# Attention inputs and routing in groups of four pairs, with router logits as columns of the output projection

### What is the reference?

```python
x = x + xattn(layernorm(x), ctx, ctx, mask)       # 16 heads, softmax, output projection Wo
t = layernorm(x)                                  # the FFN's input
logits = t @ Wr + br                              # 8 experts
gate, idx = max(softmax(logits)), argmax(logits)
xn = layernorm(t) * ln_g + ln_b
h = relu(xn @ W1[idx] + b1[idx])                  # 128 -> 512
x = x + (h @ W2[idx] + b2[idx]) * gate            # 512 -> 128
```

### What does the change do?

Projections, normalization scalings, residuals and routing are now done (statistics and key blocks stay per pair, residuals go by two) once for four pairs (GP = 4), with 512-column projections and with routing instructions that cover four pairs each; which step does what is fixed by `unit_at` and `group_at`. All inputs have buffers of their own in SBUF, and a third layout of x (transposed) is loaded.

```diff
+GP = 4
+NG = NP // GP
+NU = NG
+UR = 4
+FIRST, LAST = -10, NP + 11
...
+def unit_at(step, lag):
+
+    u, rest = divmod(step - lag - GP + 1, GP)
+    return u if rest == 0 and 0 <= u < NU else None
+
+
+def group_at(step, lead):
+
+    g, rest = divmod(step + lead, GP)
+    return g if rest == 0 and 0 <= g < NG else None
...
+        XT = sb("XT", [P, T])
+        C = sb("C", [P, T])
...
+        Kb = sb("Kb", [P, 3, 4, P])
+        VB = sb("VB", [P, 3, 2 * GP, H // 2, 2, DK + 1])
...
+        psPV = ps[:, 6, 0:H * (DK + 1)]
+        psO = ps[:, 6, 0:2 * OW].rearrange("p (k c) -> p k c", c=OW)
+        psR = ps[:, 6, 0:GP * E]
...
+            load_x(0)
+            sp.dma_start(Wa[:], wa).then_inc(s_wa, 16)
+            load_c(0)
+            for g in (1, 2):
+                load_x(g)
+                load_c(g)
+            load_t(0)
+            load_x(3)
+            load_c(3)
             sp.wait_ge(s_empty, 2)
             sp.dma_start(rows[E * T:E * T + P, :], empty[:]).then_inc(s_last, 16)
-            fill(0)
-            load(-1, 0)
-            load(-1, 1)
-            for j in range(0, A1):
+            for g in range(4, NG):
+                for j in range(4):
+                    fill(4 * (g - 4) + j)
+                load_x(g)
+                load_c(g)
+                load_t(g - 3)
+            for g in range(NG - 3, NG):
+                load_t(g)
+            for e in range(E):
+                fill(16 + 2 * e)
+                fill(17 + 2 * e)
+                sp.dma_start(WA[:, e:e + 1, :], wpk[e:e + 1].rearrange("e p n -> p e n")).then_inc(s_we, 16)
```

GpSimd raises the variances of four pairs to the power -0.5 in one instruction, and writes the token numbers:

```diff
+                if (u := unit_at(i, 7)) is not None:
+                    pool.wait_ge(s_ve2, 2 * u + 2)
+                    g.tensor_tensor(out=row[:, u % UR, :, OW + 3:RT], in0=ve2[:, u % 2, :, :],
+                                    in1=half[:, None, :].to_broadcast([P, GP, 2]), op=ALU.pow).then_inc(s_rs2, 1)
+                    g.iota(row[:, u % UR, :, OW + 1:OW + 2].bitcast(I32), pattern=[[P, GP], [0, 1]], base=GP * P * u,
+                           channel_multiplier=1).then_inc(s_tok, 1)
```

ScalarE now does the first normalization's scaling, and copies values and transposed attention outputs four pairs at a time:

```diff
+                if (u := unit_at(i, 4)) is not None:
+                    act.wait_ge(filled[6], nth("onT", u))
+                    if u >= 1:
+                        act.wait_ge(filled[6], nth("o1", u - 1))
+                    a.activation(OT[:], ps[:, 6, :], ACT.Copy).then_inc(freed[6], 1)
...
+                        src = ps[64 * h2:64 * h2 + 64, 7, :].rearrange("k (b j d) -> k b j d", b=2 * GP, d=DK)
+                        last = a.activation(VB[64 * h2:64 * h2 + 64, gr % 3, :, :, h2, 0:DK], src, ACT.Copy)
+                    last.then_inc(freed[7], 1)
...
+                for k in range(GP):
+                    if (gr := group_at(i, 7 - k)) is not None:
+                        act.wait_ge(s_nm1, gr + 1)
+                        if gr >= 2:
+                            act.wait_ge(filled[7], nth("xnT", gr - 2))
+                        a.activation(xn[:, gr % 2, k, :], X[:, GP * gr + k, :], ACT.Identity, bias=nm1[:, gr % 2, k:k + 1],
+                                     scale=rs1[:, gr % 2, k:k + 1]).then_inc(s_xn, 1)
```

On VectorE the residual is added for two pairs at a time, with the eight logit columns beside it:

```diff
+            def residual(u, m):
+                dve.wait_ge(filled[6], nth(f"o{m}", u))
+                dve.wait_ge(s_xb, u + 1)
+                wait(dve, s_bo, 2 if u == m == 0 else 0)
+                if m == 0 and u >= UR:
+                    dve.wait_ge(r_out[u % UR], rows_out(u - UR))
+                v.tensor_tensor(out=row[:, u % UR, 2 * m:2 * m + 2, 0:OW], in0=psO,
+                                in1=xb[:, u % 2, 2 * m:2 * m + 2, :], op=ALU.add).then_inc(freed[6], 1)
...
+                if (u := unit_at(i, 5)) is not None:
+                    residual(u, 0)
+                if (u := unit_at(i, 6)) is not None:
+                    residual(u, 1)
+                if (u := unit_at(i, 11)) is not None:
+                    dve.wait_ge(filled[6], nth("r", u))
+                    v.tensor_tensor(out=pt2[:], in0=psR.rearrange("p (k e) -> p k e", e=E), in1=oh[:, u % 2, 1:GP + 1, :],
+                                    op=ALU.mult).then_inc(freed[6], 1)
+                if 0 <= i < NP:
+                    dve.wait_ge(s_s, i + 1)
+                    v.tensor_reduce(out=mx[:, i % 2, :], in_=psS.rearrange("p g (i k) -> p g i k", k=S), axis=AX.X,
+                                    op=ALU.max).then_inc(s_mx, 1)
+                if (u := unit_at(i, 8)) is not None:
+                    dve.wait_ge(s_rs2, u + 1)
+                    v.tensor_tensor(out=lgm[:], in0=row[:, u % UR, :, 0:E], in1=row[:, u % UR, :, OW + 4:RT].to_broadcast([P, GP, E]),
+                                    op=ALU.mult).then_inc(s_lgm, 1)
+                    v.scalar_tensor_tensor(out=row[:, u % UR, :, OW:OW + 1], in0=mv2[:, u % 2, :, 0:1], scalar=-1.0,
+                                           in1=row[:, u % UR, :, OW + 3:OW + 4], op0=ALU.mult, op1=ALU.mult).then_inc(s_nm2, 1)
+                if (u := unit_at(i, 9)) is not None:
+                    dve.wait_ge(s_lmx, u + 1)
+                    wait(dve, s_lex, u)
...
+                    v.scalar_tensor_tensor(out=nm1[:, gr % 2, :], in0=mv1[:, gr % 2, :, 0], scalar=-1.0, in1=rs1[:, gr % 2, :],
+                                           op0=ALU.mult, op1=ALU.mult).then_inc(s_nm1, 1)
+                if 0 <= i < NP:
+                    dve.wait_ge(s_mx, i + 1)
+                    wait(dve, filled[5], i - 1)
+                    v.tensor_tensor(out=Pr[:, i % 2, :].rearrange("p (g i k) -> p g i k", g=4, k=S),
+                                    in0=psS.rearrange("p g (i k) -> p g i k", k=S),
+                                    in1=mx[:, i % 2, :].rearrange("p (g i) -> p g i", g=4)[:, :, :, None].to_broadcast([P, 4, 4, S]),
+                                    op=ALU.subtract).then_inc(s_sub, 1)
...
+                    dve.wait_ge(filled[6], nth("pv", p))
+                    v.reciprocal(rsum[:, p % 2, :, None], o[:, :, DK:DK + 1]).then_inc(s_rc, 1)
...
+                    v.tensor_tensor(out=On[:, p % 8, :].rearrange("p (h d) -> p h d", d=DK), in0=o[:, :, 0:DK],
+                                    in1=rsum[:, p % 2, :, None].to_broadcast([P, H, DK]), op=ALU.mult).then_inc(freed[6], 1)
```

```diff
+            for i in range(FIRST, LAST):
+                if 0 <= i < NP:
+                    q, c = i // GP % 2, P * (i % GP)
+                    pe.wait_ge(freed[7], nth("q", i // GP))
+                    pe.wait_ge(s_kb, i + 1)
+                    wait(pe, s_sub, i)
+                    wait(pe, s_pen, 3 if i == 0 else 0)
+                    wait(pe, s_const, 9 if i == 0 else 0)
+                    for j in (0, 2, 1, 3):
+                        m = j // 2
+                        mm(psS[:, j, :], eye2[64 * m:64 * m + 64].rearrange("p a b -> p (a b)"),
+                           pen[64 * m:64 * m + 64].rearrange("p a b -> p (a b)"), start=True, stop=False, skip_group_check=True)
+                    for j in range(4):
                         for b in range(2):
+                            last = mm(psS[64 * b:64 * b + 64, j, :],
+                                      QT[32 * j:32 * j + 32, q, c + 64 * b:c + 64 * b + 64],
+                                      Kb[32 * j:32 * j + 32, i % 3, :, 64 * b:64 * b + 64],
                                       start=False, stop=True, skip_group_check=True)
                     last.then_inc(s_s, 1)
+                if 0 <= i - 2 < NP:
+                    p = i - 2
+                    pe.wait_ge(freed[4], p + 1)
+                    pe.wait_ge(freed[5], p + 1)
+                    pe.wait_ge(freed[7], nth("v", p // GP))
+                    wait(pe, freed[6], nth("pv", p) - 1)
                     for j in range(H // 2):
                         for b in range(2):
                             last = mm(psPV[64 * b:64 * b + 64, 18 * j:18 * j + 18],
+                                      PT[:, p % 2, 128 * j + 64 * b:128 * j + 64 * b + 64],
+                                      VB[:, p // GP % 3, 2 * (p % GP) + b, j, :, :].rearrange("p a b -> p (a b)"),
                                       start=True, stop=True, skip_group_check=True)
+                    last.then_inc(filled[6], 1)
+                if 0 <= i - 1 < NP:
+                    p = i - 1
+                    pe.wait_ge(s_p, p + 1)
+                    for m in range(2):
+                        wait(pe, freed[4 + m], p)
+                        for j in range(4):
+                            last = nc.tensor.transpose(ps[:, 4 + m, 128 * j:128 * j + 128],
+                                                       Pr[:, p % 2, 128 * (4 * m + j):128 * (4 * m + j) + 128], ident[:])
+                        last.then_inc(filled[4 + m], 1)
+                if (gr := group_at(i, 5)) is not None:
+                    pe.wait_ge(c_in[gr], 16)
+                    wait(pe, s_wa, 16 if gr == 0 else 0)
+                    wait(pe, freed[7], nth("k", gr) - 1)
```

(188 more changed lines are left out.)

595 lines of the change are left out of this document (249 added, 346 removed).

### What did one profiled run look like?

The page is one execution under the profiler, slowest core; times in us unless marked ns, Lnnn a source line. Parts: engine busy times, 40 slices in busy tenths (PEclk is TensorE's granted clock), DMA queues, the critical chain, the costliest instruction groups (busy, mean ns, idle before and its releaser), DMA issues.

```text
span 393.0 us, 10023 instructions
## 1 busy us (share of the span) xinstructions
PE 303.1 (77%) x3066; PEld 240.2 (61%) x3066; DVE 304.9 (78%) x1159; ACT 202.0 (51%) x548; POOL 163.5 (42%) x220
## 2 busy tenths in 40 slices
PE   0449888788998878877798988963079898978990
PEld 0327656556875655654585776762078887867880
DVE  1247899999989999999999999756747776767771
ACT  1127666466456555646546465511056666656650
POOL 3314445455435545545544543333104443434442
PEclk9999989978568997999968595555569999999997
DMA  5955543234325333424324324000011112112110
GB/s 127 416 132 145 147 137 104 84 111 136 87 85 155 93 90 107 136 84 139 110 85 133 89 84 125 10 14 14 16 42 43 54 54 61 42 50 64 54 32 3
DMA packets 58228, 36.31 MB, mean 92 GB/s; under 512 B 5295, under 2 KB 56116, under 8 KB 58176
## 3 DMA queue, kind: packets, MB, share of 16 engines
q1 hardware_dynamic: 54592, 31.30, 27.5%
q0 software_dynamic: 2272, 4.27, 3.3%
q10 hardware_dynamic: 1312, 0.11, 0.5%
HBM read 14.03 MB, written 22.09 MB: 92 GB/s over the span
## 4 chain that ended last, share of the span: by engine, by line
issue 37%; DVE 31%; POOL 15%; DMA 6%; PE 5%; DVEq 2%; ACTq 1%; POOLq 1%; SPq 0%; ACT 0%
POOL rows_dram L355 5%; DVE Pr L539 3%; DVE mx L535 3%; POOL rs L333 3%; POOL row L343 3%; DMA out<-ot,G 3%; DVE hT L660 3%; DVE xt L500 3%; DVE xh L648 3%; DVE ot L669 2%; POOL xb L338 2%; POOL Kb L348 2%; DMA G<-rows_dram 2%; DVE yb L667 2%; DMA Wr<-in_wr 1%
## 5 line engine op out<-in xcount | busy, mean ns | idle before, releaser
L366 POOL DMA_INDIRECT out<-ot,G x39 | 39.8, 1020 | 67.8 <-DVE ot L669 66.7
L343 POOL TENSOR_TENSOR row<-ve,half 128x2 f32<-128x2 f32 x32 | 24.7, 771 | 103.1 <-DVE ve L589 103.1
L413 ACT ACTIVATE Pr<-Pr,rowany 128x1024 f32<-128x1024 f32 x32 | 36.7, 1148 | 59.8 <-DVE Pr L539 59.8
L706 PE MATMUL ps<-ident,Pr 128*128 128x128 f32 x256 | 51.2, 335 | 0.1
L396 ACT ACTIVATE PT<-ps 128x512 f32<-128x512 f32 x64 | 38.2, 597 | 18.4 <-PE ps L706 17.6
L706 PEld LDWEIGHTS ps<-ident,Pr 128*128 128x128 f32 x256 | 37.0, 173 | 16.8 <-issue 9.1
L796 PE MATMUL ps<-xg,WR 128*128 128x128 f32 x312 | 45.5, 291 | 0.0
L752 PE MATMUL ps<-VB,PT 128*64 128x18 f32 x1024 | 42.1, 228 | 0.3 <-ACT GT L403 0.3
L535 DVE TENSOR_REDUCE mx<-ps 128x16 f32<-128x1024 f32 x32 | 38.9, 1216 | 3.3 <-PE ps L695 3.3
L807 PE MATMUL ps<-WR,hT 128*128 128x128 f32 x312 | 41.2, 276 | 0.0
L796 PEld LDWEIGHTS ps<-xg,WR 128*128 128x128 f32 x312 | 39.5, 199 | 1.4
(11 more groups left out here) (113 smaller groups left out, 633.8 us busy)
## 6 DMA issues: line engine op xcount, KB each, us to landing
rows_dram<-empty SPq DMA_DIRECT2D x32, 528.0 KB, 4.4
WA<-in_wpk SPq DMA_DIRECT2D x8, 578.0 KB, 9.2
G<-rows_dram SPq DMA_DIRECT2D x39, 66.0 KB, 1.9
X<-in_x SPq DMA_DIRECT2D x32, 64.0 KB, 4.1
C<-in_ctxT SPq DMA_DIRECT2D x32, 64.0 KB, 1.8
Cv<-in_ctxT SPq DMA_DIRECT2D x32, 64.0 KB, 2.0
out<-ot,G POOLq DMA_INDIRECT x39, 2.3
rows_dram<-row,posi POOLq DMA_INDIRECT x32, 2.5
```

What stands on the lines that cost most here:

```text
L366: g.indirect_dma_start(out=out, out_offset=bass.IndirectOffsetOnAxis(ap=G[:, q, D + 2:D + 3].bitcast(I32), axis=0), in_=ot[:, q, :], in_of ...
L413: a.activation(Pr[:, q, :], Pr[:, q, :], ACT.Exp, scale=rowany[:, 0:1]).then_inc(s_p, 1)
L706: last = nc.tensor.transpose(ps[:, 4 + m, 128 * j:128 * j + 128], Pr[:, q, 128 * (4 * m + j):128 * (4 * m + j) + 128], ident[:])
```

### How fast was the old version?

| what | value |
|---|---|
| median of 3 runs | 397.69 us |
| profiled execution | 394.74 us, span 393.0 us, mean granted clock 0.85 |
| PE busy | 303.1 us (77%) |
| DVE busy | 304.9 us (78%) |
| ACT busy | 202.0 us (51%) |
| POOL busy | 163.5 us (42%) |
| HBM traffic | 36.31 MB, mean 92 GB/s |

### What was expected?

VectorE was taken to bound the attention steps before, TensorE and a loop through bank 6 afterwards. Start 14, steps 192, passage 24 and second stage 109 give 339 us of span, plus some 3 beyond: 342 us, range 322 to 364.

### Faster or slower?

Change in run time: -16.6%.

The kernel after takes 332.02 us (median of 4 runs, 330.87 to 341.7) against 398.81 us before (4 runs, 395.61 to 402.26): a ratio of 0.8338, 95% interval 0.8248 to 0.8428. The profiled execution took 330.89 us, its span is 329.2 us.

What follows compares the result with a forecast made beforehand.

Steps and rivals of the forecast that it cites:

- VectorE bounded most steps of the kernel before: Attention steps before the change: VectorE bounds them, busy about 6.9 us of 7.4 us a step; 4.8 us estimated afterwards.
- The length of a step: The 31 attention steps after the change: 6.2 us each, 192 us in all, 38 us less.
- the lower-clock allowance: Attention steps: some stretches at the lower clock, so 6.2 us a step taken where the loop was estimated at about 5.7.
- The start: Up to the first subtraction: inputs for four pairs in few transfers, ending near 14 us, about 7 us earlier.
- The passage between the stages: Last subtraction to first gather: 24 us in place of 32.3, with the router chain shortened and run once at the end.
- The second stage: The stage after attention and the passage to the first gather: untouched by the change, 109 us.
- TensorE and a loop through one filling of PSUM bank 6: Attention steps afterwards: limited by TensorE, 5.3 to 5.5 us, and scores, maximum, subtraction, division and one filling, about 5.7 us.
- The way to the other side: Attention with TensorE at half clock throughout: 8.3 us a step, 257 us, about 408 us total; chance of slower 0.03.

### Why was the prediction right in sum and wrong in three of its terms?

It forecast 342 us, 322 to 364; 332.02 us were measured.

- **VectorE bounded most steps of the kernel before: confirmed, and the main cause of the gain is the work taken off it.** Nearly every steady step took 7.40 us with VectorE busy 6.98 of it, at a granted clock of 0.97 as at 0.50; only where the low clock lasted into a second step did TensorE set the length (8.81 us at 0.54). The change cut VectorE's work to 4.47 us a steady step (4.8 were forecast), and 63.2 of the 63.8 us of span saved lie in the 31 steps. Two runs show it from either side. The kernel before with only the second normalization's scaling taken off VectorE (logits from raw rows) took 370.67 us against 396.85, its step at full clock 6.70 us in place of 7.40, with as many TensorE instructions. The kernel after with only the routing issued pair by pair again took 360.43 us against 332.02, though the wide projections, early loads and copies were left as they are; its steps at full clock took 6.23 us in place of 5.50, and part of the 28 us came with lower clocks of which the cause is not shown. These two parts thus come to some 26 and 28 us of about 67. The remaining 12 or so are not divided: moving the first normalization's scaling to ScalarE, the wide projections and the early loads were not run alone.
- **Fewer instructions.** The router's addition of its bias took 0.18 us for four pairs at once (32 columns) where nothing held it, and 0.16 us for each pair alone (8 columns), 0.38 for the four in a row. The Trainium skill's page "VectorE: DVE Perf Modes", section "Rules for kernel authors", advises to minimize the number of operations in a chain; the trace agrees.
- **The length of a step was mis-sized: "with some stretches at the lower clock I take 6.2 us a step".** It was 5.18 us, 161 us in place of 192. The estimate at full clock was 5.7 and the steady steps measured 5.50; but the first eight, with no or little routing, averaged 4.25 us, and the granted clock stayed at 1.00 until 164.59 us, so the lower-clock allowance was for something that came only in the last three steps. The step of the kernel before was misread too: 7.4 us came from counting from the end of the first scores to the end of the last subtraction; from subtraction to subtraction it was 7.22 on average.
- **The start was mis-sized: "the first subtraction should end near 14 us".** It ended at 24.84. The "about 7 us earlier" set 14 against the end of the first scores (20.67); the first subtraction of the kernel before ended at 27.67, so 13.7 us were forecast and 2.8 came. The first inputs were there by 6.23 us, but keys, values, transposed x and queries of a group fill PSUM bank 7 one after another, each once ScalarE has copied the one before. The transposes also waited for the fourth pair's scaling, now ScalarE's, which ran from 13.26 to 13.74 us behind its copy of the values. And TensorE takes the next group's keys before the first scores:

```profile
6.23 2.08 PE L764 MATMUL ps<-C,Wa 128*128 128x512 f32 x2 [6.23 <-DMA C<-in_ctxT]
...
9.94 1.97 PE L770 MATMUL ps<-Wb,C 128*64 128x64 f32 x32 [1.64 <-ACT KT L423]
...
13.85 1.08 PE L780 MATMUL ps<-ident,xn 128*128 128x128 f32 x4 [1.94 <-ACT xn L448]
...
15.62 2.07 PE L784 MATMUL ps<-xnT,Wb 128*128 128x512 f32 x2 [0.69 <-ACT xnT L437]
...
18.57 2.04 PE L764 MATMUL ps<-C,Wa 128*128 128x512 f32 x2 [0.87 <-ACT QT L442]
...
21.08 1.16 PE L733 MATMUL ps<-Kb,QT 32*64 32x256 f32 x16
```

- **The passage between the stages was mis-sized: 24 us were forecast from the end of the last subtraction, 34.5 came.** The last group's routing begins only when its four pairs are done, and eight scatters for the last two groups stand in a row on GpSimd, one every 1.27 us from 207.34 to 217.42 us. The first gather waits for the slot table and for all scatters: the table was ready at 214.98 us, the last scatter's issue ended at 217.42, and the gather was issued at 219.90. In the kernel before, the last scatter's issue ended at 279.31 us, the table at 282.78, and the gather followed at 283.79.
- **The second stage came as forecast,** 109.3 us for 109. The misses, 31 us too much in the steps and 11 and 10.5 too little ahead of and behind them, cancelled to 10. That the sum came so close is luck.
- **That TensorE and a loop through one filling of PSUM bank 6 would set the steps afterwards is not borne out.** TensorE was forecast to be busy 5.3 to 5.5 us a step at full clock; in four steady steps it was busy 4.61 of 5.50, so it does not set them alone. With the next pair's scores issued ahead of the filling of bank 6, which takes the filling out of the loop, the kernel took 326.53 us, 5.5 less in place of the 9 to 24 that the loop's theory gives, with overlapping intervals. What sets the steady steps of 5.50 us stays open in part; a part of it is VectorE's holds by GpSimd, in the steps of 6.9 to 7.1 us that recur every three or four (one instruction held 1.9 us in those from 97.45 and 119.47 us, another 1.3 us in those from 136.06 and 157.70).
- **The way to the other side, the half clock throughout, did not come,** so its 8.3 us a step is not tested (and its sum is 407 us, not 408). The kernel before had no room for it either: its second step in a row at the low clock took 8.81 us.

### What carries over to other kernels?

Compare the busy time of the engine that you suspect with the length of single steps, at either clock: where most steps keep their length when the clock falls (7.40 us here) and stand some 0.3 to 0.4 us above one engine's work, that engine sets them, and work taken off it counts. Look at several steps in a row, as another engine can fall behind in one step and set the next. And ask what the instruction takes when nothing holds it: taking off 0.96 us of scaling shortened the step by 0.70 only, as part of it was a hold behind GpSimd, which moved to another instruction. Short instructions on 8 columns (0.16 us) cost nearly as much as on 32 (0.18), so do them for several tiles at once, but count what the batch adds at the ends: here the passage with the last group's chain and its scatters grew by about 2 us, and inputs that were there by 6 us led to a first subtraction only at 23.6 us, behind a chain through one PSUM bank.

### What was not expected of the hardware?

VectorE's instructions with two inputs in SBUF were held while GpSimd worked on SBUF, and over several GpSimd instructions in a row: the candidate instruction of the routing, 174 ns at its shortest, took 1.93 us and ended with the second of two GpSimd instructions that followed each other, a product (the key blocks) and an addition (of x and bias); with routing by pairs four subtractions of 8 columns took 3.22 us, across a scatter's issue, a product and an addition. With GpSimd's addition moved behind the scatter the hold moved to the next such instruction (1.68 us on the one-hot) and the time stayed at 332.88 us. The kernel before had a hold as well, on an instruction with one tensor input and per-row scalars: its scaling for the second normalization, 334 ns at its shortest, took 945 ns on average, and in the step that starts at 137.79 us it ended 0.08 us behind the key blocks. The Trainium skill's page "SBUF — State Buffer", section "Who interferes with whom", has a VectorE instruction with two SBUF inputs contend with a GpSimd instruction that reads SBUF, and the order of issue decide which of them blocks. The trace agrees for the key blocks, which began before the candidate instruction (98.18 and 98.59 us). The addition began after it (99.18 us), and the candidate instruction still ended behind it, at 100.52 us; there the measurement goes beyond the page's order of issue.

GpSimd's raising to a power takes time by columns: 0.77 us on 2 columns for one pair before, 1.67 us on 8 columns for four pairs after.
